# Adjacency kernel in four sweeps: no late diagonal product, strips of at most 10 blocks, products strip by strip

## What was changed

The late product and its evacuation, combination and addition are removed, with the copy of the diagonal block; sweep 2 loads and multiplies the diagonal block in every row. A strip has at most 10 blocks instead of 12. The units of a row are sorted by strip, and within a strip the group that holds the newest result comes last. The place of a row's combination on TensorE is worked out from the cost of the blocks up to its first use (`epilogue_at`), and its place among VectorE's transposes from the strips that can be in the ring by then (`end_step`). ScalarE sums the strips of the row, and in some rows the first of the next, ahead of the evacuation.

```diff
--- before.py
+++ after.py
@@ -32,6 +32,8 @@
 ...
+import itertools
@@ -57,17 +59,14 @@
 ...
-WIDE = 12
+WIDE = 10
 ...
-LATE_BLOCKS = NB - 4
-LATE = 7
-NEXT = 1
-LEAD = 5
+LATENCY = {1: 14.0, 2: 14.0, 3: 20.0, 4: 0.0}
+BLOCK_COST = (0.86, 1.72)
 ...
-SUM_LEAD = 4
@@ -80,13 +79,12 @@
 ...
-        self.has_late = sweep == 1 and C < LATE_BLOCKS
 ...
-                (behind if latest in Js or self.has_late and C in Js else early).append((k, Js))
-        self.units = early + behind
+                (behind if latest in Js else early).append((k, Js))
+        self.units = sorted(early + behind, key=lambda unit: unit[0])
@@ -128,8 +126,7 @@
 ...
-        first = C + 1 if C < LATE_BLOCKS else C
-        runs = split(first, NB - 1)
+        runs = split(C, NB - 1)
@@ -208,36 +205,38 @@
-    epilogue_at = []
-    for n in range(len(rows)):
-        if n + 1 == len(rows):
-            epilogue_at.append(n_units)
-            continue
-        ahead = {needed_row(rows[n + 1], J) for J in rows[n + 1].units[0][1]}
-        epilogue_at.append(row_start[n + 1] + (n not in ahead))
 ...
-    begin_at = [min(epilogue_at[n] + LEAD, first_need.get(n, n_units) + 1,
-                    (epilogue_at + [n_units])[n + 1] + NEXT) for n in range(len(rows))]
 ...
+    strip_at = list(itertools.accumulate((i for _, i, _ in units), max))
+    cost_to = [0.0] + list(itertools.accumulate(sum(BLOCK_COST[rows[n].kind(J)] for J in Js) for n, _, Js in units))
 ...
+    epilogue_at, end_step = [], []
+    for n in range(len(rows)):
+        if n + 1 == len(rows):
+            epilogue_at.append(n_units)
+            end_step.append(steps_to[-1])
+            continue
+        need = first_need.get(n, n_units)
+        at = row_start[n + 1]
+        while at < min(units_to[first_strip[n + 1] + 1], row_start[n + 2] - 1) and \
+                cost_to[need] - cost_to[at + 1] >= LATENCY[rows[n].sweep]:
+            at += 1
+        epilogue_at.append(at)
+        ahead = strip_at[at - 1]
+        while ahead < strip_at[at] and free_at[ahead + 1] < at:
+            ahead += 1
+        end_step.append(steps_to[ahead + 1])
 ...
-    late_at, late_end_at = {}, {}
-    for n, r in enumerate(rows):
-        if r.has_late:
-            late_at[n] = row_start[n + 1] + LATE
-            late_end_at[n] = row_start[n + 2] - 1
-    late_rows = sorted(late_at)
@@ -260,7 +259,6 @@
 ...
-        sum_d = sb("sum_d", [P, BN])
@@ -288,16 +286,7 @@
 ...
-        ps_late = ctx.enter_context(nc.psum_tensor("ps_late", [P, CB, 2, F], FP32))
-        ps_deg = ps_late[:, 0, :, :].rearrange("p a f -> p (a f)")[:, 0:CH]
 ...
-        def diagonal(C, c):
 ...
+        ps_deg = ctx.enter_context(nc.psum_tensor("ps_deg", [P, CH], FP32))
@@ -328,13 +317,8 @@
 ...
-        s_copied = sem("diagonals_copied")
 ...
-        s_late = sem("late_done")
-        s_lateev = sem("late_evacuated")
-        s_latelin = sem("late_combined")
-        s_lateadd = sem("late_added")
@@ -367,7 +351,7 @@
 ...
-                while stored < len(finished) and begin_at[finished[stored][0]] + STORE_LAG < free_at[i]:
+                while stored < len(finished) and epilogue_at[finished[stored][0]] + STORE_LAG < free_at[i]:
@@ -440,9 +424,9 @@
 ...
-            def sum_rows(u):
 ...
-                while summed[0] < len(sum_strips) and strip_first[sum_strips[summed[0]]] < u:
+            def sum_rows(strip):
 ...
+                while summed[0] < len(sum_strips) and sum_strips[summed[0]] < strip:
@@ -460,19 +444,15 @@
 ...
-                sum_rows(row_start[n] + SUM_LEAD)
+                ahead = first_strip[n + 1]
+                if n + 1 < len(rows) and free_at[ahead] + 2 < row_start[n + 1]:
+                    ahead += 1
+                sum_rows(ahead)
 ...
-                if n - 1 in late_at:
-                    sum_rows(late_at[n - 1] + SUM_LEAD)
-                    act.wait_ge(s_late, late_rows.index(n - 1) + 1)
-                    if late_rows.index(n - 1):
-                        act.wait_ge(s_latelin, late_rows.index(n - 1))
-                    nc.scalar.activation(sum_d[:], ps_single[(n - 1) % 2][:], ACT.Copy).then_inc(s_lateev, 1)
-                sum_rows(row_start[n + 1] + 1)
@@ -482,7 +462,7 @@
 ...
-                    sum_rows(begin_at[n])
+                    sum_rows(steps_to.index(end_step[n]))
@@ -631,31 +611,6 @@
 ...
-            def late_epilogue(n):
 ...
-            def copy_diagonal(n):
 ...
-            late = 0
@@ -664,21 +619,15 @@
 ...
-                    u = units_to[i] + (units_to[i + 1] - units_to[i]) * (p + 1) // steps_of[i]
-                    if rows[n].has_late and i + 1 == first_strip[n + 1] and p + 1 == steps_of[i]:
-                        copy_diagonal(n)
-                    if ended < begun and u >= min(begin_at[ended] + 1, n_units):
+                    step = steps_to[i] + p + 1
+                    if ended < begun and step > end_step[ended]:
 ...
-                    if begun < len(rows) and ended == begun and u >= begin_at[begun]:
+                    while begun < len(rows) and ended == begun and step >= end_step[begun]:
 ...
-                    if late < len(late_rows) and ended > late_rows[late] and u >= min(late_end_at[late_rows[late]] + LEAD,
-                                                                                      row_start[late_rows[late] + 2]):
-                        late_epilogue(late_rows[late])
-                        late += 1
@@ -710,26 +659,6 @@
 ...
-            def late_product(n):
 ...
-            def late_epilogue(n):
@@ -742,8 +671,6 @@
 ...
-                    pe.wait_ge(s_lateadd, len(late_rows))
@@ -791,10 +718,6 @@
 ...
-                    if n - 1 in late_at and u == late_at[n - 1]:
-                        late_product(n - 1)
-                    if n - 1 in late_at and u == late_end_at[n - 1]:
-                        late_epilogue(n - 1)
@@ -804,8 +727,6 @@
 ...
-                    if row.has_late and row.C in Js:
-                        pe.wait_ge(s_copied, late_rows.index(n) + 1)
```

## The program it belongs to

```python
h = maximum(layernorm(x), 0)
t1 = adj @ h                                 # K = 4 Chebyshev terms
t2 = 2 * (adj @ t1) - h
t3 = 2 * (adj @ t2) - t1
x = x + h @ w[0] + t1 @ w[1] + t2 @ w[2] + t3 @ w[3]

h = maximum(layernorm(x), 0)
deg = clip(adj.sum(axis=1) + 1, 1, None)
neigh = (adj @ h + h) / deg
z = relu(concatenate([h, neigh], 1) @ W + b)
out = x + z / maximum(norm(z), 1e-12)        # norm along each row
```

## Baseline

| | before |
|---|---|
| median of 3 runs | 2723.29 us (2719.33 to 2724.41) |
| profiled execution | 2724.01 us, span 2722.2 us |
| PE busy | 2173.2 us, 80% |
| PE weight loads busy | 1683.9 us, 62% |
| DVE busy | 1667.8 us, 61% |
| ACT busy | 688.7 us, 25% |
| POOL busy | 1269.6 us, 47% |
| DMA | 690.08 MB, mean 253 GB/s |
| mean granted TensorE clock | 0.892 of full |

### Its profile

The page is one execution under the profiler, slowest core; times in us unless marked ns, Lnnn a source line. Parts: engine busy times, 40 slices in busy tenths (PEclk is TensorE's granted clock), DMA queues, the critical chain, the costliest instruction groups (busy, mean ns, idle before and its releaser), DMA issues.

```text
span 2722.2 us, 29753 instructions
## 1 busy us (share of the span) xinstructions
PE 2173.2 (80%) x12008; PEld 1683.9 (62%) x12008; DVE 1667.8 (61%) x1328; ACT 688.7 (25%) x1667; POOL 1269.6 (47%) x1357
## 2 busy tenths in 40 slices
PE   2567777787888899888886899687867999998785
PEld 1344445566666677767775788566655877775453
DVE  7565555573555555466534575557465687779886
ACT  3342222222221222255111132535121122120000
POOL 4554444434444434074422363534332576667771
PEclk9787777889888899889898899788988999999887
DMA  9797777756766667587744698867766899999995
GB/s 280 263 310 235 248 243 247 247 186 231 269 242 243 200 210 258 171 216 248 263 149 191 234 317 249 241 208 212 257 223 226 266 365 340 332 338 360 364 277 182
DMA packets 220747, 690.08 MB, mean 253 GB/s; under 512 B 47554, under 2 KB 78274, under 8 KB 220610
## 3 DMA queue, kind: packets, MB, share of 16 engines
q0 software_dynamic: 163840, 652.30, 70.2%
q1 hardware_dynamic: 51776, 34.64, 5.0%
q10 hardware_dynamic: 4994, 1.25, 0.3%
HBM read 685.97 MB, written 2.10 MB: 253 GB/s over the span
## 4 chain that ended last, share of the span: by engine, by line
PE 56%; DVE 20%; POOL 7%; issue 6%; DMA 6%; ACT 4%; SPq 1%; ACTq 0%; DVEq 0%; POOLq 0%
PE ps_pair L815 40%; DVE ring L666 17%; PE ps_single L821 10%; POOL ring L408 7%; DMA ring<-in_adj_dram,index 5%; ACT ring L457 3%; PE ps_lin L757 1%; PE ps_lin L760 1%; SPq L379 1%; PE ps_single L719 1%; DMA ring<-in_adj_dram 1%; PE ps_lin L759 0%; PE ps_tr L776 0%; PE ps_lin L773 0%; PE ps_late L730 0%
## 5 line engine op out<-in xcount | busy, mean ns | idle before, releaser
L408 POOL DMA_INDIRECT ring<-in_adj_dram,index x1344 | 1268.1, 944 | 1400.4 <-PE ps_pair L815 514.7
L666 DVE STREAM_TRANSPOSE ring<-ring 128x2048 f32<-128x2048 f32 (+8 forms) x702 | 1466.6, 2134 | 705.6 <-ACT ring L457 605.5
L815 PE MATMUL ps_pair<-ring,vec 128*128 128x256 f32 x5760 | 1356.8, 397 | 266.0 <-DVE ring L666 253.7
L815 PEld LDWEIGHTS ps_pair<-ring,vec 128*128 128x128 f32 x5760 | 1137.4, 200 | 473.2 <-issue 197.8
L821 PE MATMUL ps_single<-ring,vec 128*64 128x256 f32 x4672 | 605.7, 413 | 267.0 <-DVE ring L666 261.3
L457 ACT ACTIVATE ring<-ring 128x1024 f32<-128x1024 f32 (+7 forms) x736 | 576.4, 786 | 405.6 <-DMA ring<-in_adj_dram,index 401.0
L821 PEld LDWEIGHTS ps_single<-ring,vec 128*64 128x64 f32 x4672 | 347.3, 148 | 491.6 <-issue 223.7
L480 ACT ACTIVATE sum_s<-ps_single 128x512 f32<-128x512 f32 x64 | 37.9, 593 | 745.1 <-PE ps_single L821 544.0
L457 ACT ACTIVATION_READ_ACCUMULATOR ring<-ring 128x1 f32 x736 | 139.1, 189 | 0.0
L638 DVE TENSOR_TENSOR res<-res,ps_late 128x256 f32<-128x256 f32 x12 | 5.1, 422 | 178.4 <-PE ps_late L730 178.4
L468 ACT ACTIVATE vec_t<-ps_xt 64x512 f32<-64x512 f32 x32 | 18.7, 584 | 294.5 <-PE ps_xt L709 294.5
(11 more groups left out here) (91 smaller groups left out, 551.3 us busy)
## 6 DMA issues: line engine op xcount, KB each, us to landing
ring<-in_adj_dram,index POOLq DMA_INDIRECT x1344, 7.2
ring<-in_adj_dram SPq DMA_DIRECT2D x160, 96.0 KB
ring<-in_adj_dram SPq DMA_DIRECT2D x160, 64.0 KB
ring<-in_adj_dram SPq DMA_DIRECT2D x160, 32.0 KB, 8.0
out_dram<-vec SPq DMA_DIRECT2D x64, 32.0 KB, 7.9
res<-in_x_dram SPq DMA_DIRECT2D x4, 256.0 KB, 8.2
res<-in_x_dram ACTq DMA_DIRECT2D x4, 256.0 KB, 8.7
tmp<-in_L_gnn_weight_dram ACTq DMA_DIRECT2D x2, 64.0 KB
```

Source lines behind the costliest of these rows:

```text
L408: pool.indirect_dma_start(strip_of(i)[:, g, :], None, adj_q, bass.IndirectOffsetOnAxis(ap=index[:, 0:1], axis=0), element_offset=(QN * (g ...
L666: nc.vector.transpose(blocks, blocks).then_inc(s_turned, 1)
L815: last = nc.tensor.matmul(ps_pair[n % 2][:, cells], vec[:, CB * J + c, :, :], moving, start=(pair == 0), stop=(pair == pairs - 1))
```

## Forecast, written ahead of the run

The prediction took the ring and its four actors, not TensorE or DMA alone, to bound the kernel. Its terms, 110 + 30 - 30 - 25, gave 85 us less: 2638 us, range 2530 to 2745 (8 times in 10).

## On the chip

Run time went down by 10.8%.

The changed kernel takes 2426.82 us (median, 2426.12 to 2429.75) against 2721.47 us before: ratio 0.8919, 95% interval 0.8903 to 0.8934. That is 295 us less, far under the low end of the range.

A forecast was written before the change was run, and what follows sets the result against it.

The forecast's parts named there:

- its term for sweep 1, 110 us: Sweep 1: 110 us won out of 287 us of TensorE's waits for transposes.
- What bounds the kernel: Whole span: neither TensorE nor DMA fills it; the ring with GpSimd, VectorE, ScalarE and TensorE stands between these limits.
- The late product's waits: Sweep 1: VectorE sits 178.4 us, ScalarE 171.7 us, holding up next strips; removing these waits helps win 110 us.
- Places given back strip by strip: Ring: places return after each strip instead of at the row's end, so loads start earlier; no separate size for sweep 1.
- The 30 us forecast for all that lies after sweep 1: After sweep 1: 30 us won out of 163 us of the pair products' waits for transposes.
- The diagonal blocks loaded again: 12 diagonal blocks loaded once more, 12.6 MB, 50 us at the mean rate, of which 30 us are charged as loss.
- Shorter strips: Strips over 10 blocks split; with sweep 2's longer rows, GpSimd issues 80 more loads, 76 us, beside the path.
- Short rows of sweeps 2 and 3: Sweeps 2 and 3: short rows keep less work behind which a combination hides, a loss of 25 us.
- The way to a slower kernel: Sweeps 1 to 3: late groups expose the combination in 48 rows at 3.4 us each, 2800 us; chance of slower 0.18.

## Afterwards

### Why the prediction was right in direction and far too small

The main cause of the measured 295 us is that two kinds of waits were taken off engines that run in order, both in sweep 1. One is the wait for the late product, the diagonal block multiplied once more during the next row: with the late product alone taken out, the kernel took 2567.0 us against 2726.9 us, and sweep 1 ended 198 us earlier. The other is ScalarE's order, since VectorE's transposes wait for ScalarE's sums of the matrix rows: with one line changed, so that the sums of a row stand ahead of the copies of the transposed vector and of the late product's sum, and the late product kept, the kernel took 2589.2 us, and sweep 1 ended 149 us earlier. With both edits and the units sorted by strip, but neither the new places of combination and addition nor shorter strips, it took 2413.0 us, 14 us less than the whole change.

In steps, the time went from 2726.9 us to 2567.0 without the late product, 2516.1 with the units sorted by strip, 2413.0 with the sums ahead, 2477.2 with the new places of combination and addition, and 2426.8 with strips of 10 blocks. Sweep 1 ended at 1153.7, 955.4, 947.2, 845.3, 865.9 and 866.5 us.

The step of the prediction that failed is its term for sweep 1, 110 us, where the sweep ended 287 us earlier. Two things are wrong with it: it counted on 110 us of TensorE's waits for transposes, of which 189 us went, and it left out what TensorE gets back from a higher granted clock. The points below give the numbers.

- **What bounds the kernel: right.** It said that neither TensorE nor the transfers fill the span, but that the ring's handing over holds both. With the waits gone, the transfers' share of sweep 1 is 0.94 instead of 0.71, at 321 instead of 241 GB/s, and TensorE is busy for 732 of 779 us instead of 834 of 1050. But the stretch that it gave for sweep 1, 900 to 1200 us with TensorE busy for 266 of 300, is the best of that sweep; in 300 to 600 us it was 231.
- **The late product's waits: right in kind, far too small.** The prediction took 110 us as won out of 287 us of TensorE's waits for transposes up to 1190 us. Of these 287 us, 53 lie in the start, which the change does not touch. The other 234 us fell to 45 us. The late product alone was worth 198 us of the sweep.
- **TensorE's own time in sweep 1: no term.** In the stretch from the first to the last combination, 271 us shorter, TensorE's idle time fell by 170 us (216 to 47) and its busy time by 101 us (833.8 to 732.4). The late product's matmuls had 22.9 + 13.3 us of that. The other 65 us are work that both kernels do, at a mean granted clock of 0.96 instead of 0.86: the 1920 matmuls of the pair products took 461.5 us before and 432.9 us after.
- **ScalarE's order: no term.** The prediction named VectorE's wait for ScalarE's sums, but only as held up by the copy of the late product's sum. Without the late product VectorE still waited 288.4 us for sums in sweep 1, because the sums of a row's later strips also stood behind the copy of the transposed vector. Added last, the sums ahead were worth 103 us (2516.1 to 2413.0 us), nearly all in sweep 1.
- **Places given back strip by strip: wrong sweep.** It was meant to help sweep 1. There the sorted order moved the end 8 us earlier in one pair of kernels and 10 us later in the other. It paid in sweep 2: 45 us in the one pair and 64 us in the other. The 30 us forecast for all that lies after sweep 1 was too small for sweep 2 alone.
- **The diagonal blocks loaded again: 30 us charged, 41 measured** in sweep 2 with the late product alone removed. The load was not their only cost: their matmuls took 24 us of TensorE there, and rows that had no single products before made 21 us more of combinations. Which of these sets the 41 us was not taken apart.
- **Shorter strips: put at nothing, as 76 us of GpSimd's time off the path.** GpSimd's extra loads did no harm, but the shorter strips are a gain: with strips of 12 the changed kernel took 2477.2 us, 50 us more.
- **Short rows of sweeps 2 and 3, 25 us of loss: real in sweep 3, not in sweep 2.** TensorE's pair products waited for a row's new vector in sweep 3, four times after (1399 to 1462 us), once before (who waited for whom, us, times, longest). After, then before:

  ```profile
  PE ps_pair L736 <- DVE vec L497: 24.9, 4, 10.3
  ```

  ```profile
  PE ps_pair L815 <- DVE vec L517: 5.4, 1, 5.4
  ```

  Sorting the units brings this wait: in the kernel without the late product it went from 5.4 to 26.4 us, and the changed kernel with the old order has none of it. Yet sorting made sweep 3 only 4 us longer in the one pair and 11 us shorter in the other. That sweep 3 and the rest became 18 and 15 us longer by the whole change has another cause: with strips of 12 in both, the new places of combination and addition cost 36 us in sweep 3 and 22 in the last stretch.
- **The way to a slower kernel did not come.** It was that the late groups expose the combination in nearly all of 48 rows, at 3.4 us each. The exposure exists, but four times, all in sweep 3, 24.9 us in all; sweep 2, whose rows all end in such a group, is 41 us shorter.

On the clock, one stretch before and the same after (length, busy time of TensorE, its weight loads, VectorE, ScalarE and GpSimd, then the granted clock, the transfers' share and GB/s):

```profile
300.00:600.00 300.00, 230.56 (x1332) 160.79 (x1330) 171.49 (x130) 73.77 (x140) 125.05 (x134) 0.82 0.71 241
```

```profile
300.00:600.00 300.00, 286.75 (x1701) 225.14 (x1698) 217.10 (x116) 111.54 (x210) 179.06 (x191) 0.98 0.97 336
```

TensorE was granted 0.82 of full speed on average before, with 231 of 300 us busy, and 0.98 after, with 287 us busy. A mean of 0.82 is a mixture of the two levels, 1.2 and 2.4 GHz; at 0.98 nearly all of the stretch ran at 2.4 GHz. The Trainium skill says on the page "TensorE: Matmul & The Clock Gate", section "What's actually happening", that the throttled state is the default one and that activity releases it. The trace agrees: the stretch with 13 us of idle time has 0.98, that with 69 us has 0.82.

### What to carry to other kernels

On an engine that runs in order, look at what stands behind a wait, not at what waits: work for the next tiles (here sums and transposes) belongs ahead of a copy or an addition that waits for another engine. When the same idle time has two owners, price each by taking it out alone; here they won 198 and 149 us of sweep 1. And when holes on TensorE are closed, add what its busy time loses at the higher granted clock, here 65 us.

### What the runs showed that was not expected

- A change of one line in ScalarE's order, which leaves its 1667 instructions the same, was worth 138 us of 2727 us.
- Placing combination and addition by an estimate of block costs, with ScalarE's order around them, was slower than the old fixed leads: 2477.2 against 2413.0 us at 12 blocks to a strip. VectorE's addition waits for the combination in all 16 last rows, 39.2 us in all. The old places were not tried with strips of 10, so it is open whether both gains can be had together.
- A strip of at most 10 blocks instead of 12 won 50 us in the changed kernel, although GpSimd issues 1424 loads instead of 1360, each 945 ns.
